# Input loads of the last pass of a residual convolution block issued from ScalarE's DMA queue

## The edit

The load of x for pair u (u from 3 on) leaves SyncE's program. ScalarE issues it, on its own DMA queue, after it has scaled pair u and has waited for VectorE's last operation on pair u - 3. The semaphore that the load raises and the one that VectorE waits on are the same as before. The first three loads, all stores and the reloads stay where they are.

```diff
@@ -269,8 +269,6 @@
                     cols = slice(k * PIX // 4, (k + 1) * PIX // 4) if u == 0 else slice(0, PIX)
                     sp.wait_ge(out_ready, 4 * u + k + 1)
                     sp.dma_start(dst[:, cols], src[:, cols]).then_inc(stored, 16)
-                if u + 3 < NP:
-                    sp.dma_start(x3_buffers[u % 3], pair_view(x, PAIR3[u + 3])).then_inc(x3_loaded[u % 3], 16)
                 if SPILL <= u < 2 * SPILL:
                     n = u - SPILL
                     sp.wait_ge(first_stored[n], 64 if n == 0 else 16)
@@ -485,6 +483,9 @@
                 else:
                     nc.scalar.activation(s[:, 0:PIX], s[:, 0:PIX], ACT.Identity, bias=skip_b[:, i:i + 1],
                                          scale=A2).then_inc(u_ready, 4)
+                if u >= 3:
+                    sc.wait_ge(out_ready, 4 * (u - 3) + 4)
+                    sc.dma_start(x3_buffers[u % 3], pair_view(x, PAIR3[u])).then_inc(x3_loaded[u % 3], 16)
 
         @block.vector
         def _(dve):
```

## What the kernel has to compute

```python
# x: (32, 64, 56, 56) float32; w1, w2: (64, 64, 3, 3); b, gamma, beta: (64,)
def block(x, w1, b1, gamma1, beta1, w2, b2, gamma2, beta2):
    identity = x
    out = conv3x3(x, quantize_weight(w1, 8), b1)
    out = relu(batchnorm(out, gamma1, beta1))
    out = conv3x3(out, quantize_weight(w2, 8), b2)
    out = batchnorm(out, gamma2, beta2)
    return relu(out + identity)

def reference(x, ...):
    return x + block(_gn(x), ...)     # _gn: group norm, 32 groups of 2 channels
```

## Where the time went without the edit

| | before |
| --- | --- |
| time, median of 3 runs | 577.69 us (577.23 to 578.17) |
| time of the profiled execution | 578.61 us |
| its span in the profile | 576.5 us |
| busy PE, DVE, ACT | 407.8, 443.9, 359.3 us |
| moved by DMA | 99.20 MB, mean 172 GB/s |
| HBM read, written | 61.48 MB, 35.50 MB |

### One profiled run, no edit

One profiled execution on the slowest core, in us unless ns is written; L12 is line 12 of the kernel. 1 busy time (PEld: TensorE's weight loads), 2 busy tenths in 40 slices (PEclk: granted clock), 3 DMA queues, 4 the chain that ended last, 5 costly groups with the idle time before them and its releaser, 6 DMA issues.

```text
span 576.5 us, 20493 instructions
## 1 busy us (share of the span) xinstructions
PE 407.8 (71%) x9543; PEld 334.0 (58%) x9543; DVE 443.9 (77%) x579; ACT 359.3 (62%) x263; POOL 46.4 (8%) x158
## 2 busy tenths in 40 slices
PE   2959799999999999999999999999992000000000
PEld 1636577777777779697777999999992000000000
DVE  6929789999999988666666567666665999659995
ACT  1469868778768873597767888878734995220000
POOL 3025321111221100000000000000000000000000
PEclk9979899999999999999999999999997555555555
DMA  9998036800000000029620000000033799999997
GB/s 295 418 425 343 6 122 262 321 7 7 7 6 8 11 7 7 5 101 356 245 103 3 3 3 3 2 3 4 4 115 134 274 393 419 431 428 426 427 429 315
DMA packets 15316, 99.20 MB, mean 172 GB/s; under 512 B 6656, under 2 KB 6784, under 8 KB 7808
## 3 DMA queue, kind: packets, MB, share of 16 engines
q1 hardware_dynamic: 14112, 97.61, 42.3%
q10 hardware_dynamic: 1120, 0.30, 0.3%
HBM read 61.48 MB, written 35.50 MB: 168 GB/s over the span
## 4 chain that ended last, share of the span: by engine, by line
PE 63%; DMA 14%; DVE 11%; issue 5%; ACT 3%; ACTq 1%; POOL 1%; SPq 0%; DVEq 0%
PE conv_ps L830 62%; DMA xa<-in_x_dram 10%; DVE slots L776 6%; DMA par<-in_L_conv_beta_dram 4%; DVE slots L779 3%; ACTq L337 1%; ACT slots L356 1%; ACT slots L384 1%; PE stat_ps L805 1%; DVE gn_tup L556 1%; PE conv_ps L786 1%; ACT slots L367 0%; DVE split L623 0%; ACT split L371 0%; PE conv_ps L828 0%
## 5 line engine op out<-in xcount | busy, mean ns | idle before, releaser
L830 PE MATMUL conv_ps<-split,wmat 64*64 64x385 f16 (+3 forms) x9216 | 389.0, 326 | 16.9 <-ACT slots L384 9.0
L830 PEld LDWEIGHTS conv_ps<-split,wmat 64*64 64x64 bf16 x9216 | 319.9, 108 | 78.7 <-issue 17.9
L384 ACT ACTIVATE slots<-conv_ps,par,evac_scale 128x784 f32<-128x784 f32 x128 | 128.0, 1003 | 105.2 <-PE conv_ps L830 96.0
L642 DVE BATCH_NORM_STATS2 bn_tup<-slots 128x6 f32<-128x392 f32 x256 | 127.1, 554 | 50.0 <-ACT slots L384 49.7
L628 DVE TENSOR_TENSOR split<-slots,split 128x3248 f16<-128x3248 f32 (+1 forms) x28 | 97.6, 3487 | 37.3 <-ACT split L360 37.0
L360 ACT CAST split<-slots 128x3248 f16<-128x3248 f32 (+1 forms) x28 | 79.7, 2845 | 0.1
L556 DVE BATCH_NORM_STATS2 gn_tup<-slots 128x6 f32<-128x448 f32 x112 | 61.2, 612 | 0.0
L486 ACT ACTIVATE slots<-slots,skip_b,bn_w 128x3136 f32<-128x3136 f32 x15 | 43.8, 2988 | 24.1 <-DMA slots<-y_spill 24.1
L356 ACT ACTIVATE slots<-slots,bn_w 128x3248 f32<-128x3248 f32 x15 | 46.3, 3087 | 0.0
L776 DVE SCALAR_TENSOR_TENSOR slots<-split,skip_s,slots 128x3136 f32<-128x3136 f32 x10 | 34.8, 3482 | 9.4 <-DMA split<-in_x_dram 9.4
L356 ACT ACTIVATE slots<-slots,gn_b_all,gn_s_all 128x3136 f32<-128x3136 f32 x13 | 38.9, 2995 | 0.0
(11 more groups left out here) (92 smaller groups left out, 115.4 us busy)
## 6 DMA issues: line engine op xcount, KB each, us to landing
slots<-in_x_dram SPq DMA_DIRECT2D x15, 1568.0 KB, 25.3
out_dram<-slots SPq DMA_DIRECT2D x15, 1568.0 KB, 11.6
split<-in_x_dram SPq DMA_DIRECT2D x10, 1568.0 KB, 15.0
xa<-in_x_dram SPq DMA_DIRECT2D x6, 1568.0 KB, 13.0
y_spill<-slots SPq DMA_DIRECT2D x3, 1624.0 KB, 6.3
slots<-y_spill SPq DMA_DIRECT2D x3, 1624.0 KB, 7.5
y_spill<-slots SPq DMA_DIRECT2D x3, 1568.0 KB, 6.1
slots<-y_spill SPq DMA_DIRECT2D x3, 1568.0 KB, 19.2
```

The source lines that it names most:

```text
L384: nc.scalar.activation(round_rows(slot_of(ph, t), ph, q), conv_ps[:, BUF[q], :, 0:CH], ACT.Identity, bias=par[:, 3 * ph:3 * ph + 1], scale ...
L642: ins = nc.vector.bn_stats(bn_tup[:, ((t - first) * NQ + q) * 2 + s, :], rows[:, s, :])
L830: return nc.tensor.matmul(bank[:, r0:r1, w0:w1], lhs, rows[:, top + r0:top + r1, w0 + kx - 1:w1 + kx - 1], start=n == 0 and part is hi, st ...
```

## On the chip

About level: a run takes 0.47% less time than it did.

With the change the kernel takes 576.11 us (median of 18 runs, 573.82 to 578.01) against 578.23 us for the kernel before in the same series (18 runs, 575.86 to 580.12). The ratio is 0.9953, with a 95% interval of 0.9942 to 0.9965: 2.7 us less (2.0 to 3.4), on 577.69 us an expected 575.0 us. The two medians differ by 2.1 us, which lies in that interval. The profiled execution took 574.08 us, with a span of 572.2 us.

The account below looks back on a forecast made before the run. Pass 3 was taken as bound by its transfers at 425 GB/s from 467 to 564 us. Of 3.7 us lost at the end 0.5 stays, so 577.7 - 3.2 = 574.5 us, range 572.3 to 577.0 us.

Parts of the forecast that it names:

- The stretches where the DMA engines are saturated: Pass 3 from 467 to 564 us, DMA engines fully busy at 425 GB/s: not shortened unless the rate itself changes.
- 3.7 us of transfer time are lost at the end: End of pass 3: 288 GB/s for 7.4 us and 315 GB/s for 5.1 us, against 5.0 and 3.8 us at 425 GB/s.
- The two queues share the rate evenly: Loads of x in pass 3: 1.6 MB at about 212 GB/s take 7.6 us, wanted 13.9 us after issue.
- VectorE hardly waits and is done near 557 us: Pass 3: with loads on their own queue VectorE should hardly wait for x and be done near 557 us.
- 0.5 us of the lost time stays: End of pass 3: of the 3.7 us lost, 0.5 stays for the last store's latency, so 3.2 us are won.
- ScalarE's new waits: Pass 3: they cost nothing, as ScalarE's scaling of 3.0 us still runs about three pairs ahead.
- The strongest way to the other side: Saturated 100 us: two queues at a 4% lower rate cost 4 us, for 578.5 us; slower by over 0.2% had chance 0.08.

## Review

### Why the prediction was right

The forecast was 574.5 us, 3.2 us less, in a range of 572.3 to 577.0. Measured were 2.7 us less (2.0 to 3.4) by the ratio, and 2.8 us in pass 3 of the two traces. The cause of the outcome is that VectorE, no longer held back by loads queued behind stores, is done 15.5 us before the end of the span in place of 5.5 us, so the stores drain without a gap: in the 5 us ahead of the last 5 us the DMA engines moved 206 GB/s before and 437 GB/s after. This is in pass 3, the last 135 us of the program, where ScalarE scales each pair of images, VectorE combines it with a fresh load of x and SyncE stores it. Two experiments bear on it. With only the last load put back in SyncE's queue behind a store, the stretch ahead of the last store fell to 321 GB/s and pass 3 took 132.9 us; the ratio, 0.9955 (0.9938 to 0.9973), is not clearly apart from that of the change, so this rests on the trace. With one queue as before, but each load issued ahead of its store, the stretch held 427 GB/s.

- The stretches where the DMA engines are saturated can't get shorter unless the rate changes. Right: 426 GB/s in 97 us with one queue and with two. VectorE's waits for x fell there (34.78 us busy in 48 us before, 45.93 after), and that gained nothing by itself. Taken together, pass 3 less the transfer time lost in its last stretches (what falls short of 428 GB/s there) is 130.3 to 131.6 us in all eight traces of the study, though the kernels differ by 5.6 us in pass 3.
- 3.7 us of transfer time are lost at the end, as the DMA engines wait for VectorE's last pairs. Right in size: 3.8 and 3.9 us in two traces of the kernel before. But VectorE's work and the latencies were only a part of it. The 16 parts of the last load landed over 2.5 us, and VectorE waited for the last of them, 1.8 us after their mean. With only the last load put back in the queue of the stores they landed over 1.1 us, 0.5 us after their mean, and the gap was 1.2 us in place of 2.6. The difference between 1.8 and 0.5 us is about the whole difference between the gaps.
- The two queues share the rate evenly, 7.6 us for a load, VectorE hardly waits and is done near 557 us. Right: each queue moved 214 GB/s between 483.5 and 531.5 us, a load took 7.47 us at 215 GB/s, VectorE waited 0.4 us a pair and was done at 556.7 us. The Trainium skill, "DMA: Bandwidth & Descriptors", section "Queues, rings and completion order", says that each DMA engine takes packets in turn from the queues that have work for it; by that rule two busy queues get half each, and the trace agrees.
- 0.5 us of the lost time stays, for the latency of the last store. This term was too small: 1.3 and 1.8 us stay in the two traces of the change. About 1.0 us of it passes after the last byte, and the rest, 0.4 and 0.8 us, is that the engines end the last store apart. Put in place of 0.5, the gain is 3.7 - 1.3 = 2.4 us or, with 1.8, 1.9 us. That the forecast came as near as it did is thus in part luck. The rest of the 2.8 us lies in the part ahead of the end: without the lost time pass 3 has 130.7 and 131.1 us in the two traces before and 130.3 and 130.4 after. Two traces of one kernel differ by up to 0.4 us there, and what this rest is stays open.
- ScalarE's new waits cost nothing. Right: they come to 41.4 us, and none of VectorE's waits in pass 3 is for ScalarE's scaling, apart from 1.2 us at the first pair, as before.
- The strongest way to the other side, a lower rate of two queues, didn't come: no loss in 97 us.

A rival that wasn't in the forecast: any load on a queue of its own gains. It is refuted: with the last three loads alone moved, the kernel took 1.7 us more than before (ratio 1.0029, 1.0017 to 1.0042), as the last load left in the old backlog was slowed by the second queue (19.0 us to landing in place of 15.9) and VectorE was late.

Another rival: the order in one queue would have been enough. For the gap it was: with one queue and each load issued ahead of its store none was left ahead of the last store. Yet this kernel hardly gained (0.9983, 0.9967 to 1.0000). It lost 1.5 us at the end to DMA engines that ended 2.6 us apart and 1.4 us in one early stretch. So the second queue went with something beyond the order: late in pass 3 (the loads of pairs 10 and 11) the 16 parts of a load landed over 0.5 to 1.3 us in all four traces with nearly all loads on ScalarE's queue, and over 2.3 to 3.0 us in the four others. Why they do, and why the early stretch was slow, the runs don't show.

The same page of the Trainium skill says, in "Issuing engines are not separate DMA queues", that DMAs from several engines interleave on the same 16 DMA engines and that issuing from more than one only saves issue time. The first half agrees with the 426 GB/s. For the second the measurement decides: an issue took 0.3 to 1.0 us of SyncE, against 15.2 us in the median that a load took to land, and VectorE's waits were for these landings. Pass 3 fell by 2.8 us by the order in which the bytes moved.

### What to carry to other kernels

In a stage bound by its transfers, a wait of a compute engine for a load costs nothing as long as stores stand in the queue; what counts is whether the queue runs dry before the last store can be issued. So look at the DMA rate in the last 10 us, and set what stands behind the last load against compute plus latency from there. While both queues are busy a second queue gives its loads half the rate here, and it lets them pass the backlog of stores, but it also slows a load that is still in the old backlog. So where some loads are moved and some stay, look at the ones left behind: with only the last three moved the kernel lost 1.7 us, while with all but the last moved, and that one issued ahead of its store, it gained as much as with all (ratio 0.9948, 0.9930 to 0.9966). And look at how far apart the 16 parts of a load land, as the engine that waits for it waits for the last part.

### What the runs showed of the hardware

- The 16 DMA engines can drift apart: the 16 raises of the semaphore of one 1.6 MB load (pairs 10 and 11) came over 2.3 to 3.0 us in the four traces with loads and stores in one queue until then, and over 0.5 to 1.3 us in the four traces with these loads on a queue of their own. At the end it shows as steps of 75, 50, 25 and 25 GB/s in half microseconds, at 25 GB/s for one engine. What drives them apart stays open.
- Two busy queues moved 214 GB/s each over 48 us, one with the loads of x and the other with stores and reloads.
- A store that moves alone runs at 401 GB/s, the mix of loads and stores at 426 to 430 GB/s, and the span goes on for 1.0 us after the last byte of the last store.
